# A layer of terrace attention and FFN on eight cores: projections, weight conversion and stage order rebuilt

**Profiler page.** How to read it: one execution, slowest core, us unless ns; L and a number is a source line. 1 busy time by engine, 2 the same in 40 slices (tenths; PEclk the granted TensorE clock), 3 DMA queues, 4 the chain that set the end, 5 groups by cost and what they waited for, 6 DMA issues and landing times.

```text
span 2929.6 us, 50114 instructions; the slowest of 8 cores (2909.0 to 2929.6 us)
## 1 busy us (share of the span) xinstructions
PE 2389.6 (82%) x16096; PEld 1006.8 (34%) x16096; DVE 1632.6 (56%) x2919; ACT 1341.0 (46%) x3235; POOL 396.3 (14%) x384
## 2 busy tenths in 40 slices
PE   0249668999999999998561896899999999999957
PEld 0124223333334333333221443333333433333323
DVE  0712117767876786776124321776687577677612
ACT  0302136665665665664002223665566566566510
POOL 0000001111111111111140000111111111111105
PEclk9999879999999999999785898899999999999979
DMA  9499963444334533442488335443433353443149
GB/s 174 125 217 252 254 164 106 136 124 136 112 105 153 140 98 116 139 121 45 141 279 217 117 150 154 109 134 106 154 113 107 124 159 99 129 132 115 38 120 311
DMA packets 161805, 419.39 MB, mean 143 GB/s; under 512 B 49552, under 2 KB 72336, under 8 KB 159504
## 3 DMA queue, kind: packets, MB, share of 16 engines
q1 hardware_dynamic: 142288, 346.96, 39.3%
q0 software_dynamic: 14656, 52.44, 9.6%
q10 hardware_dynamic: 4608, 16.78, 1.4%
HBM read 349.01 MB, written 102.76 MB: 154 GB/s over the span
## 4 chain that ended last, share of the span: by engine, by line
PE 51%; DVE 16%; DMA 15%; issue 9%; ACT 5%; another core or an unknown queue 2%; POOLq 1%; DVEq 1%; SPq 1%; POOL 0%; ACTq 0%
PE ps_xy L1446 14%; PE ps_xy L1464 11%; DVE pool L1090 5%; DVE nm L995 4%; PE ps_pm L1321 4%; PE ps_s L1201 3%; DMA pool<-wguT 2%; PE ps_s L1300 2%; DMA pool<-scr_wd 2%; ACT pool L751 2%; DMA pool<-yD 2%; DMA scr_gu<-pool 2%; PE ps_s L1208 2%; PE ps_pm L1385 2%
## 5 line engine op out<-in xcount | busy, mean ns | idle before, releaser
L1446 PE MATMUL ps_xy<-pool 128*128 128x512 bf16 x3072 | 792.7, 382 | 21.5 <-DVE pool L1105 21.4
L762 ACT ACTIVATE pool<-ps_s,nm 128x1024 bf16<-128x1024 f32 (+4 forms) x480 | 478.6, 997 | 427.7 <-DVE nm L995 424.6
L995 DVE TENSOR_REDUCE nm<-ps_s 128x1 f32<-128x1024 f32 (+4 forms) x480 | 510.0, 1063 | 146.5 <-PE ps_s L1305 124.7
L1464 PE MATMUL ps_xy<-pool 128*128 128x512 bf16 x1536 | 379.2, 387 | 39.6 <-DMA pool<-scr_wd 26.2
L1090 DVE TENSOR_TENSOR pool<-pool 128x1024 bf16<-128x1024 bf16 (+8 forms) x768 | 365.6, 518 | 24.2 <-PE ps_pm L1388 19.9
L1446 PEld LDWEIGHTS ps_xy<-pool 128*128 128x128 bf16 x3072 | 246.8, 98 | 346.3 <-issue 147.6
L407 POOL TENSOR_TENSOR pool<-pool,rt 128x768 bf16<-128x768 bf16 x128 | 190.5, 1504 | 997.7 <-DVE rt L1046 997.5
L751 ACT ACTIVATE pool<-ps_s,nm 128x192 bf16<-128x192 f32 x512 | 208.6, 419 | 192.8 <-DVE nm L985 189.3
L1105 DVE SCALAR_TENSOR_TENSOR pool<-pool,ps_xy 128x512 f32<-128x512 f32 x192 | 131.9, 687 | 174.2 <-ACT pool L820 168.6
L985 DVE TENSOR_REDUCE nm<-ps_s 128x4 f32<-128x768 f32 x128 | 119.8, 936 | 189.3 <-PE ps_s L1287 189.3
L1300 PE MATMUL ps_s<-pool 64*128 64x512 bf16 (+3 forms) x928 | 189.8, 373 | 41.0 <-ACT pool L751 34.0
(11 more groups left out here) (130 smaller groups left out, 2937.5 us busy)
## 6 DMA issues: line engine op xcount, KB each, us to landing
pool<-scr_gu SPq DMA_DIRECT2D x192, 512.0 KB, 3.5
pool<-scr_wd SPq DMA_DIRECT2D x64, 768.0 KB, 7.7
pool<-x SPq DMA_DIRECT2D x64, 512.0 KB, 10.1
pool<-qD SPq DMA_DIRECT2D x64, 256.0 KB, 5.9
pool<-kD SPq DMA_DIRECT2D x64, 256.0 KB, 6.5
pool<-qtD SPq DMA_DIRECT2D x64, 256.0 KB, 7.8
out<-pool ACTq DMA_DIRECT2D x32, 512.0 KB, 7.1
pool<-wguT POOLq DMA_DIRECT2D x8, 1536.0 KB, 22.2
```

The source lines that it names most:

```text
L762: a.activation(out=self.E[:, e0:e0 + w], in_=self.ring[sl][:, 0:w], func=AF.Exp, bias=self.nm[hp][:, j:j + 1], accum_out=self.acc[hp][:, j ...
L995: ch.did(v.tensor_reduce(out=self.nm[n % 2][:, j:j + 1], in_=self.ring[sl][:, 0:w], axis=AXX, op=ALU.max, negate=True), s["mx"], NPC * n + ...
L1446: mm = t.matmul(ps, self.wgu[U % NWG][:, 1024 * part + 128 * dc:1024 * part + 128 * dc + 128], self.xb[:, 512 * dc:512 * dc + 512], start= ...
L1464: mm = t.matmul(ps, self.h[:, 512 * hc + 128 * tc:512 * hc + 128 * tc + 128], self.wd[:, 512 * hc:512 * hc + 512], start=hc == 0, stop=hc ...
```

**Old kernel.**

- median of 3 runs: 2948.27 us (2933.3 to 3019.61)
- profiled execution, time and span: 2931.1 us, 2929.6 us
- busy: PE, DVE, ACT, POOL: 82%, 56%, 46%, 14%
- DMA packets' data: 419.39 MB, mean 143 GB/s

**Computes.**

```python
def _layernorm(x, axis=-1, eps=1e-5):
    m = jnp.mean(x, axis=axis, keepdims=True)
    v = jnp.var(x, axis=axis, keepdims=True)
    return (x - m) / jnp.sqrt(v + eps)

def attn(hidden_states, Wq, Wk, Wv, Wc, terrace_mix, index_decays, mega_decays):
    # b=2 per core, L=2048, d=1024, H=16 heads, seg=64, Dh=64, r=32
    q = (hidden_states @ Wq.T).reshape(b, L, H, Dh)
    k = (hidden_states @ Wk.T).reshape(b, L, H, Dh)
    v = (hidden_states @ Wv.T).reshape(b, L, H, Dh)
    scores = jnp.einsum('bnhd,bmhd->bhnm', q, k) / jnp.sqrt(jnp.float32(Dh))
    # causal mask; terrace mask: own and previous segment only
    att_t = jax.nn.softmax(scores_t, axis=-1)
    out_t = jnp.einsum('bhnm,bmhd->bhnd', att_t, v).reshape(b, H, r, seg, Dh)
    att = jax.nn.softmax(scores, axis=-1)
    awc = att.reshape(b, H, r, seg, L) * jnp.exp(index_decays)[None, :, None, :, None]
    pcs = awc.sum(axis=-2)          # sum over the 64 rows of a segment
    # w: exclusive decayed running sum of pcs over segments, normalized
    kv = jnp.einsum('bhrs,bshd,bshe->brhde', w, k, v)
    out_lin = jnp.einsum('brlhd,brhde->bhrle', qc, kv)
    y = tw * out_t + (1.0 - tw) * out_lin
    return y @ Wc.T

# FFN: int32 weights, HIDDEN = 3072
gate = jnp.einsum('bsd,hd->bsh', x, wg)
up = jnp.einsum('bsd,hd->bsh', x, wu)
h = jax.nn.silu(gate) * up
ffn = jnp.einsum('bsh,dh->bsd', h, wd)

x = L0_attn_hidden_states           # (16, 2048, 1024) f32, two sequences per core
xn = _layernorm(x, axis=-1)
s = attn(xn, ...)
g = _silu(ffn(xn, ...))
return x + s * g
```

**Patch.**

- The FFN conversion ahead of the main stage is gone. In the main stage of sequence 0, block 0 of the FFN takes its weights by casting loads of the int32 tensors on GpSimd's queue, straight into the tiles that the matmuls read, and SyncE's queue stores those tiles as the bf16 copies for the later blocks.
- Wq and Wk are loaded by pair of heads (eight loads of 128 x 2048), Wv in one piece; for sequence 1 they come from bf16 copies stored during sequence 0.
- The projection goes through the first 1024 rows of all pairs and then through the second 1024 rows; it begins after 8 of the 16 LayerNorm chunks, and the others are normalized and transposed inside it. The decay tables are computed behind it.
- The output stage of sequence 0 and the LayerNorm of sequence 1 are interleaved, with no barrier from there to the end of the projection; two barriers per sequence are left of four. The output is added in place of the loaded x, and stored from SyncE's queue. Some loads of the next stage are issued ahead of its barrier.
- The segment sums (`pe_pcs`) give every 128 keys to one of four column groups of the array in turn, in place of every 512 keys: 107 matmuls per head in place of 55, with the same columns in all.

```diff
+def pcs_table():
+
+    out = []
+    for pos in range(16):
+        c = PERM[pos]
+        for part, k0, k1 in ((0, 0, min(8, c)), (1, 8, c)):
+            for g in range(4):
+                if k0 + g < k1:
+                    out.append((pos, part, g, k0 // 4, (k1 - k0 - g + 3) // 4, k0 + g))
+        if c > 0:
+            out.append((pos, 2, (c - 1) % 4, (c - 1) // 4, 0, c - 1))
+        out.append((pos, 3, c % 4, c // 4, 1, c))
+    return out
...
-            self.pool_weights(g, b)
-            self.barrier(g, 4 * b)
-            if b == 0:
-                self.pool_cast(g, 4, 12)
-            self.barrier(g, 4 * b + 1)
+            if b > 0:
+                self.pool_out(g, b - 1)
+            g.wait_ge(s["lntr"], NCH * (b + 1))
+            for par in range(2):
+                g.memset(self.Ews[par], 0.0)
+            g.memset(self.Ew, 0.0).then_inc(s["su_p"], 1)
+            g.wait_ge(s["su_p"], 3 + b)
+            self.barrier(g, 2 * b)
             self.pool_main(g, b)
-            self.barrier(g, 4 * b + 2)
-            for lc in range(NCH):
-                it = b * NCH + lc
-                g.wait_ge(s["sx"], it + 1)
-                g.wait_ge(s["fx%d" % (lc % 4)], 32 * (4 * b + lc // 4 + 1))
-                if lc >= 4:
-                    g.wait_ge(s["fo%d" % (lc % 4)], 16 * (4 * b + lc // 4))
-                g.tensor_tensor(out=self.of[lc % 4], in0=self.tf[lc % 2], in1=self.xf[lc % 4],
-                                op=ALU.add).then_inc(s["xo"], 1)
-            self.barrier(g, 4 * b + 3)
-
-    def pool_weights(self, g, b):
+            self.barrier(g, 2 * b + 1)
+        self.pool_out(g, NB - 1)
...
+    def pool_gu(self, g, u):
+
+        s = self.sem
+        if u >= NWG:
+            g.wait_ge(s["gu"], 2 * (u - NWG + 1))
+            g.wait_ge(s["cs%d" % (u % NWG)], 16 * (u // NWG))
+        g.dma_start(out=self.wgu[u % NWG], in_=self.wguT[u]).then_inc(s["lc%d" % (u % NWG)], 16)
+
+    def pool_wd(self, g, dh):
+
+        s = self.sem
+        for q in range(4):
+            if dh == 1:
+                if q < 3:
+                    g.wait_ge(s["wf"], q + 1)
+                else:
+                    g.wait_ge(s["dn"], 4)
+                g.wait_ge(s["cd%d" % q], 16)
+            g.dma_start(out=self.wd[:, 3072 * q:3072 * q + 3072].rearrange("p (u m) -> p u m", u=6),
+                        in_=self.wdT[6 * q:6 * q + 6, :, 512 * dh:512 * dh + 512].rearrange("u p m -> p u m")
+                        ).then_inc(s["pd%d" % q], 16)
...
-        g.wait_ge(s["su_p"], 3 + b)
+            for u in range(NWG - 1):
+                self.pool_gu(g, u)
+            self.pool_wd(g, 0)
         for i in range(17):
             n = b * H + i
             for hs in range(32):
+                kind, u, part = self.ffn_part(16 * i + hs // 2 - SH)
+                if b == 0 and hs % 2 == 0:
+                    if kind == "gu" and part == 1 and u + NWG - 1 < NHC:
+                        self.pool_gu(g, u + NWG - 1)
...
-            for lc in range(NCH):
-                it = b * NCH + lc
-                if lc >= 8:
-                    sy.wait_ge(s["lnx"], it - 7)
...
-            for p in range(8):
+                for lc in range(6, 14):
+                    self.sp_x(sy, 0, lc)
+                self.sp_xn(sy, 0, 0)
+            else:
+                self.sp_out(sy, b - 1)
+                sy.dma_start(out=self.wv_sb, in_=self.scr_v).then_inc(s["wvr"], 16)
+            for p in range(16):
+                half, w = p // 8, 16 * b + p
                 j = p % 2
-                u = 8 * b + p
-                sy.wait_ge(s["qe"], 2 * u + 2)
-                sy.dma_start(out=self.qD[b, p], in_=self.q_st[j]).then_inc(s["sq%d" % j], 16)
-                sy.dma_start(out=self.qtD[b, p], in_=self.qt_st[j]).then_inc(s["sq%d" % j], 16)
-                sy.wait_ge(s["ke"], 2 * u + 2)
-                sy.dma_start(out=self.kD[b, p], in_=self.k_st[j]).then_inc(s["sq%d" % j], 16)
+                cols = slice(1024 * half, 1024 * half + 1024)
+                if p < 2:
+                    self.sp_x(sy, b, 14 + p)
+                sy.wait_ge(s["qe"], w + 1)
+                sy.dma_start(out=self.qD[b, p % 8][:, cols], in_=self.q_st[j]).then_inc(s["sq%d" % j], 16)
+                sy.dma_start(out=self.qtD[b, p % 8][:, cols], in_=self.qt_st[j]).then_inc(s["sq%d" % j], 16)
...
-                if b == 0:
-                    self.sp_cast(sy, 4 + p, 5 + p)
+                if p in (1, 5, 9):
+                    self.sp_xn(sy, b, (p + 3) // 4)
...
+            sy.wait_ge(s["fo%d" % k], 16 * 4 * NB)
+
+    def sp_x(self, sy, b, lc):
+        s = self.sem
+        it = b * NCH + lc
+        if lc >= 6:
+            sy.wait_ge(s["lnx"], it - 5)
+        sy.dma_start(out=self.xin[lc % 6],
+                     in_=self.x[b, lc * 128:lc * 128 + 128, :]).then_inc(s["x%d" % (lc % 6)], 16)
...
+    def sp_xf(self, sy, b, lc):
+        s = self.sem
+        if lc >= 4:
+            sy.wait_ge(s["fo%d" % (lc % 4)], 16 * (4 * b + lc // 4))
+        sy.dma_start(out=self.xf[lc % 4], in_=self.x[b, lc * 128:lc * 128 + 128, :]).then_inc(s["fx%d" % (lc % 4)], 16)
+
+    def sp_gf(self, sy, b, lc):
+        s = self.sem
+        if lc >= 4:
+            sy.wait_ge(s["sx"], b * NCH + lc - 3)
+        sy.dma_start(out=self.gf[lc % 4], in_=self.gD[b, lc * 128:lc * 128 + 128, :]).then_inc(s["fx%d" % (lc % 4)], 16)
...
+    def sp_ostore(self, sy, b, lc):
+        s = self.sem
+        sy.wait_ge(s["xo"], b * NCH + lc + 1)
+        sy.dma_start(out=self.out[b, lc * 128:lc * 128 + 128, :], in_=self.xf[lc % 4]).then_inc(s["fo%d" % (lc % 4)], 16)
+
+    def sp_out(self, sy, b):
+        s = self.sem
+        nxt = b + 1 if b + 1 < NB else None
+        self.sp_yf(sy, b, 0)
+        for lc in range(4):
+            self.sp_gf(sy, b, lc)
+        if nxt is not None:
+            for lc in range(3, 6):
+                self.sp_x(sy, nxt, lc)
+        self.sp_yf(sy, b, 1)
+        for lc in range(NCH):
+            if lc > 0:
+                self.sp_ostore(sy, b, lc - 1)
+            if 4 <= lc + 2 < NCH:
+                self.sp_gf(sy, b, lc + 2)
+                self.sp_xf(sy, b, lc + 2)
+            if lc in (4, 8):
+                self.sp_yf(sy, b, lc // 4 + 1)
+            if nxt is not None:
+                if lc % 2 == 0:
+                    sy.dma_start(out=self.wqk_sb[lc // 2], in_=self.scr_qk[lc // 2]).then_inc(s["wr%d" % (lc // 2)], 16)
+                elif lc >= 3:
+                    self.sp_x(sy, nxt, 6 + lc // 2 - 1)
+                if lc == 11:
+                    self.sp_xn(sy, nxt, 0)
+        if nxt is not None:
+            self.sp_x(sy, nxt, 13)
+        self.sp_ostore(sy, b, NCH - 1)
...
+    def sp_cast(self, sy, kind, u, part):
+
+        s = self.sem
+        if kind == "gu" and part == 1 and u < NHC:
+            sy.wait_ge(s["lc%d" % (u % NWG)], 16 * (u // NWG + 1))
+            sy.dma_start(out=self.scr_gu[u], in_=self.wgu[u % NWG]).then_inc(s["cs%d" % (u % NWG)], 16)
+            if 4 <= u < 8:
+                self.sp_wds(sy, u - 4, 0)
+        if kind == "dn" and part == 0 and 4 <= u < 8:
+            self.sp_wds(sy, u - 4, 1)
+
+    def sp_wds(self, sy, q, dh):
+        s = self.sem
+        sy.wait_ge(s["pd%d" % q], 16 * (dh + 1))
+        sy.dma_start(out=self.scr_wd[dh, :, 6 * q:6 * q + 6, :],
+                     in_=self.wd[:, 3072 * q:3072 * q + 3072].rearrange("p (u m) -> p u m", u=6)
+                     ).then_inc(s["cd%d" % q], 16)
...
         ch = Chain(v, self.sem["vself"])
         self.dve_setup(v, ch)
         for b in range(NB):
-            self.dve_ln(v, ch, b)
-            self.barrier(v, 4 * b)
+            if b == 0:
+                for lc in range(4):
+                    self.dve_stats(v, ch, b, lc)
+                self.dve_rstd(v, ch, b, 0)
+                for lc in range(4, 8):
+                    self.dve_stats(v, ch, b, lc)
+                    self.dve_xn(v, ch, b, lc - 4)
+                self.dve_rstd(v, ch, b, 1)
+                for lc in range(4, 8):
+                    self.dve_xn(v, ch, b, lc)
+                for lc in range(8, 12):
+                    self.dve_stats(v, ch, b, lc)
+                self.dve_rstd(v, ch, b, 2)
+            else:
+                for lc in range(2):
+                    self.dve_stats(v, ch, b, lc)
+                nst = 2
+                for lc in range(NCH):
+                    self.dve_out(v, ch, b - 1, lc)
+                    if lc >= 3 and lc % 2 == 1:
+                        self.dve_xn(v, ch, b, lc // 2 - 1)
+                    if nst < 12 and lc in (0, 1, 2, 4, 6, 8, 9, 10, 12, 14):
+                        self.dve_stats(v, ch, b, nst)
+                        if nst % 4 == 3:
+                            self.dve_rstd(v, ch, b, nst // 4)
+                        nst += 1
+                self.dve_xn(v, ch, b, 7)
             self.dve_proj(v, ch, b)
-            self.barrier(v, 4 * b + 1)
+            self.barrier(v, 2 * b)
```

(196 more changed lines are left out.)

460 lines of the change are left out of this document (220 added, 240 removed).

**Predicted.** TensorE was taken to limit the two main stages, so gains had to come from the stretches around them, where DMA and waits set the pace: 2931 - 100 - 50 - 65 - 20 - 15 + 25 = 2706 us; predicted 2705 us, range 2640 to 2790.

**Outcome.** Change in run time: -7.4%.

The kernel went from a median of 2941.87 us to 2718.19 us (five runs of each); the ratio is 0.9258, with a 95% interval of 0.9237 to 0.9279. The profiled execution after has a span of 2713.2 us.

What follows compares the result with a forecast made beforehand.

Steps and rivals of the forecast that it cites:

- Start of the first projection: Prologue: without the conversion, constants land near 50 us and the projection can start near 85 us, about 100 us less.
- First projection: First projection stage: some 225 us against about 165 us for the undisturbed second, so 50 us more gained.
- DMA traffic: First projection: the claim that DMA shared with the conversion costs a third of TensorE's time (19.99 us busy of 30).
- Middle: Between first output stage and second projection: interleaving hides LayerNorm behind a DMA-limited output stage, 65 us of 95 gained.
- Earlier head loads and shorter ends: Two head loads issued earlier, and shorter ends, were together to give 20 us.
- Segment sums: Segment sums, 127.4 us of TensorE: twice as many matmuls over four even groups save perhaps 15 us.
- The conversion in the main stage: First quarter of a main stage: conversion nearly fills the DMA engines there, charged as 25 us given back.
- The sum of engine time: Conversion in the main stage: 18.9 MB need about 123 us of all engines within about 250 us, close to full.
- The feared case: Main stage: 24 int32 loads each wait their landing time, TensorE stalls 350 us, about 3080 us; slower by over 2%: 0.02.

**Why the prediction was right.**

**The main cause.** The kernel became 7.4% faster, about 217 us, and all of that came from the stretches around the two main stages: they lost 224 us, the main stages together grew by 8 us. The largest single cause is that the FFN weight conversion no longer stands ahead of the first main stage. Taking the conversion out of the kernel before, with the FFN computing on other values of the same sizes, gave a ratio of 0.9694, 90 us, and let the first main stage begin 98 us sooner (318.0 us in place of 416.0). The price, conversion inside the main stage, is 25 us: the new kernel without any conversion had a ratio of 0.9172 against 0.9258. So moving the conversion nets 65 us, and the other changes together are worth more: between the old and the new kernel, both without conversion, lie 153 us (0.9694 and 0.9172). These are in the main an earlier start of the first main stage (264.1 us in place of 318.0), 70 us in the middle and 24 to 30 us of segment sums.

**Start of the first projection: 100 us forecast, 107 us measured; the mechanism only half.** The prediction said that x and the constants came late behind the conversion's loads, and that they would land near 50 us and the projection start near 85 us. The constants were there at 48.6 us and it started at 79.9 us. But it put the delay on the sharing of DMA bandwidth, and that is only 21 of the 107 us: the constants landed at 69.6 us before. Of the rest, 41.7 us were a wait for SyncE at the barrier, which had conversion stores to issue first; so the conversion makes up 63 us. Another 24 us were the decay tables on VectorE, which the prediction left out and which the change moved behind the projection: from the constants to the first transpose it took 37.6 us before (to 107.2 us) and 13.7 us after (to 62.3 us), and in the old kernel without conversion, with the constants there at 48.8 us, the first transpose still came at 86.5 us. The last 20 us are eight LayerNorm chunks in place of 16 ahead of the projection (17.6 us in place of 37.8). Of the main stage's earlier start those chunks gave 19 us (with all 16 first, it began at 283.2 us), and of the whole 20 us by the ratios, 14 us by the profiled spans.

**First projection: 50 us forecast, 45 us measured, 41 of them the conversion.** The size was about right, in part by luck. The prediction took the second projection, undisturbed, to be 165 us long; it took 187.3 us, so the first was 42 us longer and not 60. Without the conversion the old kernel's first projection took 187.8 us, 41 us less: 33 us of them TensorE's idle time and 8 us its busy time (183.7 us against 175.5 us, at a granted clock of 0.93 and then 0.87 against 0.98). The kernel after gains 8 us more on this stage, as TensorE waits 4.3 us at a barrier where it had waited 12.5 us for the first head's keys, and gives up 5 us to the transposes of eight chunks, which are now inside it (184.2 us, against 179.5 us with all 16 chunks ahead). "DMA traffic" was also too loose a name for the cause. The chain of waits from 151 to 356 us was loads and stores of the conversion in turn, through two staging buffers (a ring), with the stores of q and k in order behind them on SyncE's queue. With the wait at the barrier moved into the projection, the projection began 39 us sooner, became 39 us longer (268.0 us), and the whole stayed the same (ratio 1.0013). So the end of the ring, not the barrier and not TensorE's start, set the main stage's start. The order by itself, first half of the rows and then second half, speeds nothing up: without the conversion the old order took 187.8 us, with 12.3 us of waiting for the first head's keys in it, and the new order with all 16 chunks ahead of it 179.5 us, with 4.3 us of waiting, which leaves 175.5 and 175.2 us.

**Middle: 65 us forecast, 70 us measured, the reason wrong.** The step that failed is that the gain comes from interleaving, as the LayerNorm hides behind an output stage that is itself limited by DMA. With the LayerNorm of the second sequence after the output stage again, the stretch was 128.6 us, against 123.7 us interleaved and 193.6 us before. Interleaving is worth 5 us (medians of the eight cores: 129.1 against 124.0 us); the time of the whole kernel is too uncertain there to say more (ratio 0.9326, 0.9249 to 0.9403). The other 65 us are in what this run kept, and the traces divide them. The loads of x start ahead, with no f32 weights beside them (which of the two counts was not tried): the first transposes wait 20.1 us after the output stage, where they waited 48.4 us. And eight chunks in place of 16 stand ahead of the projection, 17 us in place of 46 us. Their sum is 28 + 29 = 57 us; a barrier that ended on GpSimd's queue (5.9 us before, 1 us in this run) and an output stage that is 3 us shorter make up the rest.

**Earlier head loads and shorter ends: 20 us forecast; the head loads gave 15 us in waits, the ends nothing.** TensorE's wait ahead of the first head fell from 12.5 to 4.3 us in the first sequence and from 12.2 to 5.3 us in the second. But only 2 us of that show in the second projection's stage (185.1 us, against 187.3 us), as it now also holds the transposes of eight chunks; the other 8 us stand in the first projection's 45. The last output stage took 97.0 us, against 97.4 us: its loads of x were issued ahead, but the x tile now also carries the output, so that a load waits for a store, and SyncE waited 17.8 us for stores in eight pieces there. These are comparisons of the two traces; nothing of it was tried alone.

**Segment sums: 15 us forecast, 24 to 30 us measured.** The term was sized too low. TensorE's time for them fell from 127.4 us to 97.0 us, 30 us, and with the old sums put back the kernel had a ratio of 0.9359 against 0.9258, 30 us more, and a profiled span 24 us longer. As TensorE sets the pace in the main stages, nearly all of its saved time is kernel time. A head's sums go in four quarters, and three of them have 4608 columns in either form; in the traces such a quarter takes 1.07 us as 14 matmuls and 0.75 us as 25. By the kernels' code the fullest of the four column groups gets 2048 to 2112 of these columns in the old form and 1344 in the new one, so the time goes with the fullest group. On that, the Trainium skill, "TensorE: Matmul & The Clock Gate", section "Why this matters for your kernels", says that matmuls whose outputs take fewer than 128 partitions, as the 32 of these, run concurrently when each lands in a distinct column group. The traces agree: four full-width matmuls of 512 columns, 2048 columns in all, take 1.04 us, as long as the old form takes for 4608.

**The conversion in the main stage: 25 us forecast, 25 us measured.** The sum of engine time (123 us of loads in a stretch of 250 us) had said that it would nearly fit, and it did: the DMA share from 294 to 444 us was 0.94, and TensorE waited 12.5 us once, for an early gate and up load, and 14.7 us in three pieces for down weights. The feared case, each of 24 loads waiting its full landing time, did not come about: up to three loads are issued ahead of use, and a load, a third of the size of those before, landed in 9.2 us (median). It showed once, in small: the load issued at 292.55 us took 34.1 us, and that is the wait of 12.5 us.

**The sum.** Terms of -100, -50, -65, -20, -15 and +25 us gave -225 us; the profiled executions differ by 216 us. That the total was so close owes something to luck, to misses that cancel: by the stages, 17 us too much for heads and ends, and 9 to 15 us too little for the sums; and the start of the projection and the middle came out right in size, though part of the reason given for the first and most of that for the second were wrong.

**What to carry to other kernels.**

A stage ahead of the bottleneck's stage is judged by the chain of waits, not by the waits of the bottleneck engine: that engine saw 41.7 us at a barrier, and removing just that wait bought nothing, because a ring of loads and stores through two buffers had its end elsewhere. Work that only DMA does belonged, here, beside a stage where compute sets the pace, with loads issued ahead of use: 90 us ahead of the main stage became 25 us inside it. And before crediting an interleaving, see whether the loads that were started early and the work that was simply moved out do not give the same without it.

**What the runs showed of the hardware.**

Small transfers on one queue took as long as the big casting loads on another. The 64 KB constant took 61.5 us from issue to landing beside weights and conversion loads, 40.7 us in the same kernel without conversion, and 39.5 us in the kernel after; the f32 weights of Wv, issued by GpSimd 4 us sooner, took 41.5 us in the second of these. The Trainium skill, "DMA: Bandwidth & Descriptors", section "Queues, rings and completion order", says that a DMA engine takes its queues in turn, a packet at a time; the trace of the kernel after agrees in that small transfers landed 13.0 to 39.5 us after their issue while the load of Wv took 44.3 us, and it shows how little that helps 13 of them in a row: the last landed at 48.6 us.

Matmuls of 128x64 to 128x256 in four column groups went through at 4608 columns in 0.75 us, with a weight load for each of the 25. The forecast of 15 us had left room for a cost of twice as many matmuls and weight loads; TensorE's busy time for the sums fell by 30 us in spite of them.
